# Sixfold stored query and key rows, an interleaved seam, and a split sixth expert in a two-loop transformer kernel

### What does this kernel compute?

```python
x = L0_attn_x                                   # (8, 512, 128) float32
xn = _layernorm(x)
x = x + _L0_attn_ref(xn, ...) + _L0_ffn_ref(xn, ...)
xn = _layernorm(x)
x = x + _L1_attn_ref(xn, ...) + _L1_ffn_ref(xn, ...)

def _L0_attn_ref(x, ...):       # 16 heads of 8, latent keys and values, rotary, causal
    q = (x @ W_q) ...; lat = layernorm(x @ W_dkv); k = lat @ W_uk; v = lat @ W_uv
    scores = einsum('bhqd,bhkd->bhqk', rope(q), rope(k)) / sqrt(8)
    return (softmax(where(causal, scores, -inf)) @ v) @ W_o
def _L0_ffn_ref(x, ...):        # 32 experts of 64, four of them weighted per token, one shared
    hidden = silu(x @ gate_w[e]) * (x @ up_w[e]); mixed = sum_e weight[e] * (hidden @ down_w[e])
    return mixed + shared(x)
def _L1_attn_ref(x, ...):       # causal convolution, gated delta rule over 512 steps, 8 heads of 128,
    ...                         # output projection, then a router and 8 experts of 64, two per token
def _L1_ffn_ref(x, ...):        # 8 dense experts of 512, gelu, weighted by the router
    h = gelu(x @ w1[e] + b1[e]); out = sum_e weight[e] * (h @ w2[e] + b2[e])
```

### What does the change do?

First loop:
- The DRAM tensors for queries and keys hold all six parts of each row together (`(P, 6, S)` in place of `(3, P, S)`), repeated parts stored more than once. A load then fills 48 partitions for four head pairs: 8 loads a pass in place of 24, in two halves with semaphores of their own. The first half may be loaded once half of the `exp` products are made; the `max` steps of each half wait for that half alone.
- `fT` and `fq` of the next pass go from ahead of the `exp` steps to behind the third and the fifth of them, and what follows them moves later; `fnorm` goes from the tenth expert step to just ahead of the `exp` steps.
- The first `gu` of the next pass is issued between `nd` and `attn_out`, and the `max` steps are spread four to each expert step, from the first on.

Second loop:
- The sixth dense expert is accumulated in two parts: two of its four steps go ahead of the inverse (`tr`), with an addition (`facc`) of their own in the recurrence. The steps left behind the recurrence are two fewer.
- The steps `cz`, `sz` and the last part of `h5` (now `h5w`), and the expert weights (`mw`) of the closing mixture, change places.

```diff
-QSPLIT = (0, 0, 1, 0, 2, 1)
-KSPLIT = (0, 1, 0, 2, 0, 1)
-KROWS = 6 * HD
+KINDS = 6
+KROWS = KINDS * HD
...
-    order, n = [("gu", 0)], 0
+    order, n = [], 0
     for p in range(1, PR0 + 1):
-        many = 0 if p == 1 else 6 if p in (2, 3) else 4
+        many = 4
...
-        if p == 10:
-            order.append(("fnorm",))
-    order += [("maxneg", 1), ("hid", PR0), ("wbd", PR0 - 1), ("maxrows", 1), ("wbd", PR0), ("fT",), ("fq",)]
-    ahead = {(0, 2): [("flat",)], (0, 9): [("flatT",)], (1, 1): [("fk",)], (1, 6): [("fv",)], (1, 7): [("froute",)],
-             (2, 3): [("fw",)]}
+    order += [("maxneg", 1), ("hid", PR0), ("wbd", PR0 - 1), ("maxrows", 1), ("wbd", PR0), ("fnorm",)]
+    ahead = {(0, 2): [("fT",)], (0, 4): [("fq",)], (0, 8): [("flat",)], (1, 2): [("flatT",)], (1, 6): [("fk",)],
+             (1, 10): [("fv",)], (1, 11): [("froute",)], (2, 6): [("fw",)]}
...
-    order += [("pv", NQ - 1), ("nd",), ("attn_out",)]
+    order += [("pv", NQ - 1), ("nd",), ("gu", 0), ("attn_out",)]
...
-HBANK = (1,) + (7,) * 19 + (2,) * 12
-OBANK = (6, 6, 2, 3, 6, 3, 5, 3)
+HBANK = (1,) + (7,) * 21 + (2,) * 10
+PARTS = ((0, 4, 6), (4, 8, 6), (8, 12, 2), (12, 16, 3), (16, 20, 6), (20, 22, 6), (22, 24, 3), (24, 28, 5), (28, 32, 3))
...
-    order += [("sub", 3), ("cz", 2), ("cz", 3), ("facc", 3), ("stat2",)] + ffn(2) + ffn_rest() + [("sz", 2), ("sz", 3), ("facc", 4)]
+    order += [("sub", 3), ("cz", 2), ("facc", 3), ("stat2",)] + ffn(2) + ffn_rest() + [("facc", 4)]
+    order += ffn(2) + ffn_rest() + [("sz", 2), ("sz", 3)]
...
             def scratch_out(b, k):
-                planes = lambda scr, lo, hi: scr[lo:hi].rearrange("s p n -> p s n")
                 sp_.wait_ge(*s["v_qs3"].at(b, 1, k))
-                sp_.dma_start(planes(scrq, 0, 3), qs3).then_inc(*s["d_scrq"].up16)
+                for t, planes in ((0, 3), (3, 2), (5, 1)):
+                    sp_.dma_start(scrq[:, t:t + planes, :], qs3[:, 0:planes, :]).then_inc(*s["d_scrq"].up16)
                 sp_.wait_ge(*s["v_ks3"].at(b, 1, k))
-                sp_.dma_start(planes(scrk, 0, 2), ks3[:, 0:2, :]).then_inc(*s["d_scrk"].up16)
-                sp_.wait_ge(*s["d_scrq"].at(b, 16, k))
-                sp_.dma_start(planes(scrk, 2, 3), ks3[:, 2:3, :]).then_inc(*s["d_scrk"].up16)
+                for t, plane, times in ((0, 0, 3), (3, 1, 2), (5, 2, 1)):
+                    if k and plane == 2:
+                        sp_.wait_ge(*s["p_score"].at(b, 6 * NQ))
+                    sp_.dma_start(scrk[:, t:t + times, :], ks3[:, plane:plane + 1, :].broadcast_to((P, times, S))
+                                  ).then_inc(*s["d_scrk"].up16)
...
-            def scratch_in(b, k):
-                if k:
+            def scratch_in(half, b, k):
+                if k and half:
                     sp_.wait_ge(*s["p_score"].at(b, 12 * NQ))
...
                     for hh in range(2):
-                        for t, kind in enumerate(kinds):
-                            rows = 64 * hh + HD * t
-                            part = bass.AP(tensor=scr.tensor, offset=kind * P * S + hh * HD * S,
-                                           ap=[[S, HD], [2 * HD * S, NP], [1, S]])
-                            sp_.dma_start(dst[rows:rows + HD, :, :], part).then_inc(*s["d_" + name].up16)
+                        part = bass.AP(tensor=scr.tensor, offset=(2 * pairs.start + hh) * KROWS * S,
+                                       ap=[[S, KROWS], [2 * KROWS * S, NP // 2], [1, S]])
+                        sp_.dma_start(dst[64 * hh:64 * hh + KROWS, pairs, :], part
+                                      ).then_inc(*s[f"d_{name}{half}"].up16)
...
-            ahead_of_loop(scratch_out, first_weights, scratch_in)
+            ahead_of_loop(scratch_out, first_rows, first_weights, last_rows)
...
+                    if n % 32 == 0:
+                        for name in ("d_q", "d_k"):
+                            pe.wait_ge(*s[name + str(n // 32)].at(b, 32))
                     if n == 0:
-                        pe.wait_ge(*s["d_q"].at(b, 16 * 12))
-                        pe.wait_ge(*s["d_k"].at(b, 16 * 12))
```

More of the change, by code:

```diff
@@ L67 @@
 FRONT = """v_var g_rstd v_xn p_xnT a_xnT p_q v_q p_lat v_lvar g_lrstd v_lat a_lexp v_lsfc p_latT v_latT p_k v_k p_v
-    v_qs3 v_ks3 d_scrq d_scrk d_q d_k v_w0 p_w0T v_wt v_flink p_v""".split()
+    v_qs3 v_ks3 d_scrq d_scrk d_q0 d_k0 d_q1 d_k1 p_gate0 p_up0 v_w0 p_w0T v_wt v_flink p_v""".split()
 class Signal:
@@ L169, in schedule_l1 @@
         order += [("sw", c)] + ([("nrm2", last, 0)] if c else []) + inv(c, 2) + [("so1", c), ("kt", c)] + inv(c, 3)
-        order += ([("nrm2", last, 1)] if c else []) + ([("tr", c + 1)] if c < NT - 1 else []) + [("sdl", c)] + inv(c + 1, 0) + [("ss", c)]
+        order += ([("nrm2", last, 1)] if c else []) + ([("tr", c + 1)] if c < NT - 1 else []) + ([] if c else [("facc", 5)]) + [("sdl", c)] + inv(c + 1, 0) + [("ss", c)]
         order += ([("ct", last)] if c else []) + [("so2", c), ("nrm0", c)] + inv(c + 1, 1) + [("nrm1", c)]
@@ L174, in schedule_l1 @@
     order += [("swo", NT - 2)]
[L175 to L178, removed]
+    order += ffn(2) + [("nrm2", NT - 1, 0), ("nrm2", NT - 1, 1)] + ffn(1) + [("ct", NT - 1), ("facc", 6)] + ffn(1) + [("swo", NT - 1), ("h1",)] + ffn(3)
+    order += [("h2",), ("facc", 7), ("h3",)] + ffn(1) + [("h4",), ("gn",)] + ffn(2) + ffn_rest() + [("h5",), ("facc", 8), ("h5w",), ("gx",)]
+    order += [("moe1", 0), ("moe1", 1), ("mw", 0), ("mw", 1), ("gT",), ("gz",), ("down1", 0), ("gr",), ("moe1", 2), ("mw", 2), ("gzT",), ("down1", 1)]
+    order += [("gfe",), ("moe1", 3), ("mw", 3), ("gba",), ("down1", 2), ("gab",), ("gpick",), ("moe1_last",)]
     assert made == [EF * FC, EF * FC], made
@@ L308, in build @@
             v_link v_tlink v_flink v_var g_rstd v_xn p_xnT a_xnT p_q p_lat v_q v_k v_lat p_latT v_latT p_k p_v a_v
-            v_lvar g_lrstd a_lexp v_lsfc v_w0 p_w0T v_wt v_qs3 v_ks3 d_scrq d_scrk d_q d_k
-            p_gate p_up a_sg v_t v_hid p_down p_max v_max v_nm p_mT v_nmt v_nm3 d_scrm d_m d_m2
+            v_lvar g_lrstd a_lexp v_lsfc v_w0 p_w0T v_wt v_qs3 v_ks3 d_scrq d_scrk d_q0 d_k0 d_q1 d_k1
+            p_gate0 p_up0 p_gate p_up a_sg v_t v_hid p_down p_max v_max v_nm p_mT v_nmt v_nm3 d_scrm d_m d_m2
             p_score a_p p_o v_os p_nd v_att p_acc v_x1""".split()
@@ L383, in first_weights, with first_rows, last_rows @@
                     weights_in(p, b, k)
-            def scratch_in(b, k):
-                if k:
+            def scratch_in(half, b, k):
+                if k and half:
                     sp_.wait_ge(*s["p_score"].at(b, 12 * NQ))
-                for name, scr, dst, kinds in (("q", scrq, QS, QSPLIT), ("k", scrk, KS, KSPLIT)):
-                    if name == "k":
-                        sp_.wait_ge(*s["d_scrk"].at(b, 32, k))
+                pairs = slice(NP // 2 * half, NP // 2 * half + NP // 2)
+                for name, scr, dst in (("q", scrq, QS), ("k", scrk, KS)):
+                    if half == 0:
+                        sp_.wait_ge(*s["d_scr" + name].at(b, 48, k))
                     for hh in range(2):
-                        for t, kind in enumerate(kinds):
-                            rows = 64 * hh + HD * t
-                            part = bass.AP(tensor=scr.tensor, offset=kind * P * S + hh * HD * S,
-                                           ap=[[S, HD], [2 * HD * S, NP], [1, S]])
-                            sp_.dma_start(dst[rows:rows + HD, :, :], part).then_inc(*s["d_" + name].up16)
+                        part = bass.AP(tensor=scr.tensor, offset=(2 * pairs.start + hh) * KROWS * S,
+                                       ap=[[S, KROWS], [2 * KROWS * S, NP // 2], [1, S]])
+                        sp_.dma_start(dst[64 * hh:64 * hh + KROWS, pairs, :], part
+                                      ).then_inc(*s[f"d_{name}{half}"].up16)
+            def first_rows(b, k):
+                scratch_in(0, b, k)
+            def last_rows(b, k):
+                scratch_in(1, b, k)
             sp_.wait_ge(s["g_init"].sem, 3)
-            ahead_of_loop(scratch_out, first_weights, scratch_in)
+            ahead_of_loop(scratch_out, first_rows, first_weights, last_rows)
             with sp_.Fori(0, LOOPS) as b:
@@ L417, in _ @@
                 scratch_out(b, 1)
+                first_rows(b, 1)
                 first_weights(b, 1)
-                scratch_in(b, 1)
+                last_rows(b, 1)
                 sp_.wait_ge(*s["v_x1"].at(b, 1))
@@ L462, in _ @@
                 sp_.dma_start(M.rearrange("p a b -> p (a b)"), scrn).then_inc(*s["d_blk"].up16)
-                for e in range(2, 5):
+                for e in range(2, 6):
                     expert(e)
@@ L473, in _ @@
                         sp_.dma_start(dst, scratch_blocks(scrx, offset, count)).then_inc(*s["d_xu"].up16)
-                for e in range(5, EF):
+                for e in range(6, EF):
                     expert(e)
@@ L544, in fw, with fgu @@
```

(71 more changed lines are left out.)

11 lines of the change are left out of this document (5 added, 6 removed).

### What did one profiled run look like?

How to read it: one execution, slowest core, us unless ns; L and a number is a source line. 1 busy time by engine, 2 the same in 40 slices (tenths; PEclk the granted TensorE clock), 3 DMA queues, 4 the chain that set the end, 5 groups by cost and what they waited for, 6 DMA issues and landing times.

```text
span 2954.7 us, 48826 instructions
## 1 busy us (share of the span) xinstructions
PE 2509.5 (85%) x15404; PEld 1639.9 (56%) x15404; DVE 2024.2 (69%) x6329; ACT 1137.4 (38%) x2066; POOL 311.4 (11%) x236
## 2 busy tenths in 40 slices
PE   3788787888887887789889889889899899899898
PEld 1334343434343443567567567577577577577576
DVE  3658475757566674876866876866866866866966
ACT  0131313222231313544634634634634634634634
POOL 1000000000000000201201201201201201201201
PEclk9889797888988887789989989989989989899889
DMA  3322404040404132210110110110110110110110
GB/s 131 78 45 54 73 27 79 25 85 20 86 22 77 32 67 44 68 44 26 62 37 26 62 37 26 62 37 26 62 37 26 62 37 26 62 37 26 61 37 30
DMA packets 154960, 144.94 MB, mean 49 GB/s; under 512 B 81272, under 2 KB 121664, under 8 KB 154208
## 3 DMA queue, kind: packets, MB, share of 16 engines
q1 hardware_dynamic: 151712, 135.75, 18.3%
q10 hardware_dynamic: 3008, 6.36, 0.6%
HBM read 121.29 MB, written 20.77 MB: 48 GB/s over the span
## 4 chain that ended last, share of the span: by engine, by line
PE 47%; DVE 20%; issue 19%; DMA 7%; SPq 3%; ACT 2%; POOL 1%; DVEq 0%; ACTq 0%; POOLq 0%
DMA arena<-scrk 5%; PE bank L896 4%; PE bank L906 4%; PE bank L495 4%; DVE arena L1641 3%; DVE arena L1639 3%; DVE arena L1583 3%; PE bank L579 3%; SPq L396 2%; PE bank L567 2%; DVE arena L1595 2%; PE bank L883 2%; PE bank L594 2%; PE bank L865 2%; PE bank L570 2%
## 5 line engine op out<-in xcount | busy, mean ns | idle before, releaser
L906 PEld LDWEIGHTS bank<-wring,arena 128*128 128x128 f32 x2048 | 280.1, 201 | 133.5 <-issue 127.2
L896 PE MATMUL bank<-arena,wring 128*128 128x512 f32 x512 | 299.2, 671 | 57.0 <-ACT arena L1144 57.0
L1144 ACT ACTIVATE arena<-bank,w_b 128x512 f32<-128x512 f32 x256 | 175.0, 687 | 376.7 <-PE bank L896 376.4
L906 PE MATMUL bank<-wring,arena 128*128 128x128 f32 x2048 | 283.9, 286 | 17.7 <-DVE arena L1754 15.8
L1014 ACT ACTIVATE arena<-bank 128x512 f32<-128x512 f32 x136 | 81.2, 597 | 527.4 <-PE bank L567 522.5
L1583 DVE SCALAR_TENSOR_TENSOR arena<-bank,w_convw,arena 128x511 f32<-128x511 f32 (+2 forms) x384 | 254.9, 737 | 25.1 <-ACT arena L1054 25.1
L1427 DVE CUSTOM_DVE_ANT_0 bank<-bank,arena 128x128 f32<-128x128 f32 (+3 forms) x512 | 249.1, 492 | 0.0
L1023 ACT ACTIVATE arena<-bank 128x512 f32<-128x512 f32 (+1 forms) x384 | 171.0, 537 | 139.0 <-PE bank L621 137.3
L594 PE MATMUL bank<-arena 48*128 48x128 bf16 (+3 forms) x512 | 117.1, 328 | 93.3 <-DMA arena<-scrk 46.3
L495 PE MATMUL bank<-w_ident,arena 128*128 128x128 f32 (+2 forms) x652 | 121.1, 318 | 84.3 <-DVE arena L1323 34.2
L567 PE MATMUL bank<-arena 128*128 128x512 f32 x272 | 172.3, 719 | 11.0 <-ACT arena L1014 11.0
(11 more groups left out here) (279 smaller groups left out, 4797.3 us busy)
## 6 DMA issues: line engine op xcount, KB each, us to landing
wring<-in_w_last SPq DMA_DIRECT2D x66, 512.0 KB, 3.4
arena<-scrw SPq DMA_DIRECT2D x260, 128.0 KB, 3.1
arena<-scrg SPq DMA_DIRECT2D x32, 512.0 KB, 5.5
arena<-scrq SPq DMA_DIRECT2D x108, 64.0 KB
arena<-scrk SPq DMA_DIRECT2D x108, 64.0 KB
scrn<-arena SPq DMA_DIRECT2D x64, 64.0 KB, 1.9
arena<-scrn SPq DMA_DIRECT2D x8, 512.0 KB, 3.8
scrx<-arena SPq DMA_DIRECT2D x8, 512.0 KB, 3.2
```

Of the source, the lines that this page charges most:

```text
L896: mm(bank[HBANK[f]][:, :], wring[:, e % 2, k * P:(k + 1) * P], xn1T, start=True, stop=True).then_inc(*s["p_fh"].up)
L906: last = mm(bank[OBANK[e]][:, t * P:(t + 1) * P], GH[:, f % 2, t * P:(t + 1) * P], wring[:, e % 2, FC * P + k * D:FC * P + (k + 1) * D], s ...
L1144: fn(GH[:, f % 2, :], bank[HBANK[f]][:, :], ACT.Gelu_apprx_tanh, bias=W["b1"][:, f:f + 1]).then_inc(*s["a_gh"].up)
```

### What were the times without the change?

| what | before |
|---|---|
| median of 3 runs | 2946.35 us (2940.94 to 2960.23) |
| the profiled execution | 2956.49 us, span 2954.7 us |
| PE (TensorE matmul) busy | 2509.5 us, 85% |
| DVE (VectorE) busy | 2024.2 us, 69% |
| ACT (ScalarE) busy | 1137.4 us, 38% |
| POOL (GpSimd) busy | 311.4 us, 11% |
| DMA | 144.94 MB in 154960 packets |
| chain that ended last, by engine | PE 47%, DVE 20%, issue 19%, DMA 7%, SPq 3%, ACT 2% |
| largest single entry of the chain | DMA arena<-scrk 5% |
| mean granted TensorE clock | 0.892 |

### What happened to the run time?

Faster: a run takes 5.9% less time than it did.

The changed kernel takes 2771.01 us (median of 4 runs, 2768.24 to 2773.24) against 2943.64 us (median of 4, 2935.62 to 2960.23): ratio 0.9406, 95% interval 0.9364 to 0.9449.

What follows compares the result with a forecast made beforehand. TensorE was taken as the limit in mid-pass of the first loop, with time lost at the seam. From 2946 us, 72 (9 a pass, first loop) and 16 (2 a pass, second) were subtracted: 2858 us, range 2805 to 2912.

Steps and rivals of the forecast that it cites:

- The rows: First loop's seam: TensorE idles 4.51 us a pass until the key rows land; the change should take this away entirely.
- Early or wide: First loop's seam: the 4.51 us wait goes since half the rows can load while half the exp products are still to come.
- The clock: Behind the first loop's seam: granted clock 0.63, up to 4.4 us more; the clock should fall for a shorter time.
- fnorm: First loop: fT, now close behind fnorm, may hold the TensorE stream for 1 or 2 us.
- gu ahead of attn_out: First loop's seam: early gu covers most of 3.41 us idle; max steps that no longer wait cover 1.55 us.
- The second loop: Ahead of the inverse: two expert steps fill some of 3.2 idle us in 9; 2 us a pass, 16 us.
- The other side: First loop: later next-pass preparation stretches exp steps by the seam's gain plus 4 us a pass, about 2978 us; slower chance 0.04.
- The other moves as zero: Moves beyond the first loop's gain and the second loop's two expert steps were counted as zero.

### Why the prediction fell short

The direction was right, and so were the places: the seam of the first loop waited for the query and key rows, and two dense expert steps fill the wait ahead of the inverse. What takes the first wait away was named wrongly (see below), and the size was wrong: 88 us forecast, 172.6 measured, 72 against about 126 of span in the first loop (with the start and the hand-over), 16 against 60 in the second.

The main cause of the measured gain is that waits which TensorE spent idle are gone or shorter, and with them the half-clock stretches behind the long ones. Of 186.4 us of span in the profiled executions, 130.0 are idle time (445.2 to 315.2) and 56.4 are the same matmuls at a higher clock (2509.5 to 2453.1). The largest of these waits was the one for the rows: with the old storage and its 24 loads of 8 partitions put back alone, in the new order of steps, the kernel took 2852.7 us against 2771.0, 82 us more of the 173 gained, and TensorE waited 9.5 us at a seam. The next was the one ahead of the inverse: with the sixth dense expert whole again the kernel took 2848.8 us, 78 more. (The two do not simply add up with the rest, since other moves of the second loop lose time by themselves. Each of these differences can be off by up to some 15 us, by which the kernel before differed between groups of runs.)

Point by point:

- **The rows.** The forecast took the visible idle time of 4.51 us as what the rows cost. That was mis-sized. The old order already hid part of the cost: it drew expert products ahead of the first max step (the score products for the row maxima) and left the max steps out of the first expert step. In the new order, with two expert steps fewer between the output projection and the first max step, the same loads cost a wait of 9.5 us, and a pass 7.9 us. They also cost before the loop and behind it, where the forecast counted no more than one more pass: with the narrow loads the first pass ended at 215.9 us and with the wide ones at 193.5; and the second loop's first VectorE instruction had waited 11.6 us for rows of a pass that does not come, now 1.0.
- **Early or wide.** The forecast put the gain down to the first half being loaded while exp products are still to come. That step failed. With the wide loads all issued behind the last exp product the kernel took 2785.7 us, 67 less than with the narrow loads issued there in the same group of runs; the profile's passes were as short as with the whole change (122.8 and 122.9 us) and TensorE did not wait. The 14.7 us to the whole change are no more than the kernel before differed between groups of runs, so what the early half is worth stays open. It is the shape: 1536 KB in 24 loads of 8 partitions took 25.4 us from the first issue to use, in 8 loads of 48 partitions about 10. Whether the partitions or the number of loads count was not varied singly, but the narrow loads had all been issued 15.6 us before the use, and they moved 72 GB/s with the 16 DMA engines busy for 0.57 of the time, the wide ones 168 GB/s with all of them busy (1.11).
  The Trainium skill, page "DMA: Bandwidth & Descriptors", section "Why a DMA increments its semaphore by 16 and not by 1", states that a transfer is spread over the largest number of engines, up to 16, that divides the outermost dimension of both sides; by that, 8 partitions use 8 engines and 48 use 16. The traces agree (a busy share of 0.57 against 1.11; the rate rose by 2.3, where the rule alone would give 2); none of them lists which engines took part.
- **The clock.** The forecast saw the granted clock of 0.63 behind the seam and noted up to 4.4 us for it, but the sum took only 9 us for everything, less than the 9.5 idle us alone. That was too little. With useless products in the two waits of the old kernel and nothing else changed the time fell by 33 us (2937.7 to 2904.6): a pair of products behind the wait took 1.13 us in place of 2.07. After the change the expert steps of a pass run at 1.00 where they had 0.92, and the first 16 us behind the inverse's round trip at 1.00 where they had 0.58.
  The Trainium skill, page "TensorE: Matmul & The Clock Gate", section "HAM oscillation — how this bites in real kernels", describes the same: a wait for a transfer drops the clock to half, and the next products start slow, in every round of the loop. The traces agree: in the 5 us behind the wait for the rows that ends at 637 us in the old kernel the granted clock is 0.50.
- **fnorm** (the layer norm for the next pass)**.** The forecast saw only its price where it went, 1 or 2 us in the exp steps, and not what it freed where it had stood. In the middle of the expert steps, with VectorE busy 13.70 of 15 us, it held VectorE for 3.7 us and TensorE for 3.4, and the clock dipped again. Put back alone it cost 23.3 us: the expert steps 4.8 us longer, the exp steps 1.5 shorter, 2.9 us a pass.
- **gu ahead of attn_out** (the first expert products ahead of the output projection)**.** The wait there fell from 3.41 to 1.49 us as forecast, but the 1.55 us among the first expert steps, which the max steps were to cover, fell only to 1.16, and the exp steps as a whole became 1.5 us longer; the gain appears only in the expert steps, which start with that product done. This, the even spread of the max steps and the move of fT and fq were not undone singly; what the rows and fnorm leave of a pass's 13.6 us is 2.8.
- **The second loop.** The forecast valued the split by the 3.2 us of idle time and took 2 us a pass. It missed the clock behind that wait: the same 160 matmuls behind it took 15.6 us before and 10.6 after. It also missed that the change would itself widen the wait: it moves four matmuls of the gate products away from it, and without the two steps the wait is 6.1 us long. The split is worth 10.3 us a pass in the new order (221.9 to 211.6).
- **The other side.** The forecast's 2978 us stand for exp steps that stretch by what the seam gives back and 4 us more; they leave out the 16 us counted for the second loop (with them 2962). The exp steps grew by 1.5 us.
- **The other moves as zero.** They are not. Without the split the second loop is 3.4 us a pass slower than it was before (221.9 and 218.5). A part stands in the closing expert mixture, whose stretch (from the load of `mid` to the store of the output) grew; by windows, before and after:

```profile
1825.60:1859.40 33.80, 30.97 (x163) 20.91 (x162) 25.06 (x115) 16.99 (x23) 3.02 (x3) 0.95 0.12 40
```
```profile
1673.10:1709.80 36.70, 33.68 (x163) 23.39 (x162) 25.16 (x117) 17.01 (x23) 3.02 (x3) 0.86 0.11 37
```

The same 163 matmuls take 2.9 us longer, nearly all of it busy time at a lower clock (0.95 to 0.86), behind a new wait of 2.2 us for VectorE. Whether putting the expert weights back where they were would win it back was not tried.

### What carries over to other kernels?

- Value an idle wait of TensorE of some microseconds at its length and the half-clock stretch behind it; read both from the windows. Where the wait could not go, even useless products in it helped here (33 us).
- Ask what the order around a wait already hides. The idle time that is left is a lower bound of what the slow transfer costs, and a small instruction on a nearly full engine beside it can hold the full engine too.
- Look at how many partitions a load fills before looking at when it is issued: storing rows more than once, to load them 48 partitions wide, doubled the bytes stored and still won. Here fewer loads went with wider ones, and the two were not separated.

### What was not expected of the hardware?

- 24 loads of 64 KB, 8 partitions each, took 25.4 us together; the same bytes in 8 loads of 192 KB, 48 partitions each, about 10. In 5 us of the narrow ones alone the 16 DMA engines were busy for 0.57 of the time at 72 GB/s, with the wide ones alone fully at 168. Transfers issued right behind the narrow ones took 11.8 us (one of 256 KB) and 7.9 us (median of ten of 128 KB) to land, in place of 2.3 and 3.2.
- The kernel before with useless products added to two waits (five in each pass of the first loop, three in each of the second) is faster by 1.2% (0.9 to 1.5).
- The same 160 matmuls took TensorE 15.6 us behind a wait of 3.2 us, at a mean clock of 0.56, and 10.6 us with the wait filled, at 1.00.
